# The output biases of a mixture of experts: added per expert on VectorE in place of a stage of products

### What is the reference?

```python
def _L2_ffn_ref(x, Wr, br, W1, b1, g1, be1, m1, v1, W2, b2, g2, be2, m2, v2, Wo, bo):
    ...
    w = jax.nn.softmax(feat @ Wr + br, axis=-1)
    h = jnp.einsum('bfd,edh->bfeh', x, W1) + b1
    h = jax.nn.relu(_bn(h, g1, be1, m1, v1))
    h = jnp.einsum('bfeh,ehk->bfek', h, W2) + b2
    h = jax.nn.relu(_bn(h, g2, be2, m2, v2))
    y = jnp.einsum('bfeh,ehd->bfed', h, Wo) + bo
    return jnp.einsum('bfed,fe->bfd', y, w)
```

### What was edited?

The call of `bias_out` goes. `dense_experts` loads, with each expert's weights, that expert's row of the bias, repeated over 125 partitions. VectorE adds gate times this row to `m.X` ahead of the addition of the expert's product; a new semaphore `based` orders the two and lets the buffer be loaded again. VectorE's loop is now over pairs of experts with the 25 tiles written out twice, where it was over chunks with five tiles written out.

```diff
     gates(nc, m, l, LG, coef)
     if l == 2:
-        bias_out(nc, m, l, coef, m.X[:, :], False)
         dense_experts(nc, m, XT, coef, m.X[:, :])
         return
...
+        b2 = [sb(f"b2_{k}", [B, D], F32) for k in range(2)]
...
+                    sp.dma_start(b2[k][:, :], m.a[B2S[2]][ds(e, 1), :].broadcast_to([B, D])).then_inc(w_in[k], 16)
...
                         sp.wait_ge(y_ready, (e2 * 2 + k) * NBLK - NBLK + YR)
+                        sp.wait_ge(based, (e2 * 2 + k) * NBLK - NBLK + YR)
                         load_expert(e2 * 2 + k, k)
...
-                        hold(pe, w_in[k], e2 * 48 + 48)
+                        hold(pe, w_in[k], e2 * 64 + 64)
                         expert(e2 * 2 + k, k)
...
                 v.sem_inc(y_done, YB)
-                with v.Fori(0, EXP * CH) as ec:
-                    for t in range(TU):
-                        tile = (ec % CH) * TU + t
-                        y = Y[:, ds(tile * D, D)]
-                        v.wait_ge(y_ready, ec * TU + (t + 1 + YR))
-                        v.scalar_tensor_tensor(y, psy[t % 4][:B, 0:D], coef[:, ds(tile * EXP + ec // CH, 1)], y,
-                                               ALU.mult, ALU.add).then_inc(y_done, 1)
+                v.sem_inc(based, YR)
+
+                def tile(e, k, t):
+                    y, c = Y[:, t * D:(t + 1) * D], coef[:, ds(e + t * EXP, 1)]
+                    v.scalar_tensor_tensor(y, b2[k][:, :], c, y, ALU.mult, ALU.add).then_inc(based, 1)
+                    v.wait_ge(y_ready, e * NBLK + (t + 1 + YR))
+                    v.wait_ge(based, e * NBLK + (t + 1 + YR))
+                    v.scalar_tensor_tensor(y, psy[t % TU % 4][:B, 0:D], c, y, ALU.mult, ALU.add).then_inc(y_done, 1)
+
+                with v.Fori(0, EXP // 2) as e2:
+                    for k in range(2):
+                        v.wait_ge(w_in[k], e2 * 64 + 64)
+                        for t in range(NBLK):
+                            tile(e2 * 2 + k, k, t)
```

More of the change, by code:

```diff
@@ L1955, in _ @@
                         v.tensor_tensor(y[u % 2][:, t, :], psy[n % 2][:, 0:D], b2[u % NS], ALU.add).then_inc(y_out, 1)
[L1958 to L2011, removed]
@@ L2034, in dense_experts @@
         ready1, done1, ready2, done2 = (sem(n) for n in ("ready1", "done1", "ready2", "done2"))
-        y_ready, y_done = sem("y_ready"), sem("y_done")
+        y_ready, y_done, based = sem("y_ready"), sem("y_done"), sem("based")
         scaled, steps, variances, stds = sem("scaled"), sem("steps"), sem("variances"), sem("stds")
@@ L2050, in _ @@
                         sp.wait_ge(y_ready, (e2 * 2 + k) * NBLK - NBLK + YR)
+                        sp.wait_ge(based, (e2 * 2 + k) * NBLK - NBLK + YR)
                         load_expert(e2 * 2 + k, k)
                 for k in range(2):
-                    sp.wait_ge(w_in[k], 48 * (EXP // 2))
+                    sp.wait_ge(w_in[k], 64 * (EXP // 2))
             @block.tensor
```

### Where does the old version spend its time?

One profiled execution on the slowest core, in us unless ns is written; L12 is line 12 of the kernel. 1 busy time (PEld: TensorE's weight loads), 2 busy tenths in 40 slices (PEclk: granted clock), 3 DMA queues, 4 the chain that ended last, 5 costly groups with the idle time before them and its releaser, 6 DMA issues. The chain is left out here.

```text
span 6316.6 us, 67870 instructions
## 1 busy us (share of the span) xinstructions
PE 4378.0 (69%) x19190; PEld 3307.7 (52%) x19191; DVE 3099.8 (49%) x6820; ACT 1218.5 (19%) x2674; POOL 2063.7 (33%) x2236
## 2 busy tenths in 40 slices
PE   0032749879386699989695999386999755548386
PEld 0021325468354566779684555265777544436375
DVE  9993979954503311111313878786111322267702
ACT  0002820010221021030131333101333211110022
POOL 4774001001102524647241777300000277710043
PEclk9999979979598799999797989696999755568698
DMA  2011436459132534757364777461000277746066
GB/s 101 3 24 52 193 88 191 150 177 338 38 124 69 190 101 153 229 175 252 115 217 125 214 212 214 110 229 63 17 10 10 76 212 212 205 136 217 28 213 194
DMA packets 487767, 896.29 MB, mean 142 GB/s; under 512 B 73593, under 2 KB 376268, under 8 KB 484332
## 3 DMA queue, kind: packets, MB, share of 16 engines
q1 hardware_dynamic: 388828, 678.98, 32.8%
q0 software_dynamic: 96720, 212.40, 12.2%
q10 hardware_dynamic: 1950, 1.67, 0.1%
HBM read 638.24 MB, written 254.60 MB: 141 GB/s over the span
## 5 line engine op out<-in xcount | busy, mean ns | idle before, releaser
L892 POOL DMA_INDIRECT bufa<-tablea,list x832 | 788.4, 948 | 1337.7 <-DVEq L3092 984.3
L2298 PE MATMUL acc<-bufa_exact,x_res_exact 125*128 125x500 f32 (+1 forms) x1530 | 664.3, 435 | 59.2 <-DMA bufa_exact<-by_dst 39.0
L295 POOL DMA_INDIRECT edges_sorted<-list,slots x496 | 486.4, 981 | 480.5 <-POOLq L2795 224.4
L2298 PE MATMUL acc<-bufa_exact,bufb_exact 125*128 125x500 f32 (+1 forms) x1530 | 596.9, 391 | 0.0
L3397 PE MATMUL ps<-scratch,bufa 128*125 128x264 f32 x1664 | 415.2, 414 | 157.5 <-DVE bufa L917 86.1
L3397 PEld LDWEIGHTS ps<-scratch,bufa 128*125 128x125 f32 x1664 | 333.3, 203 | 239.0 <-issue 172.4
L428 POOL DMA_INDIRECT edges<-scratch,slots x391 | 375.9, 961 | 190.1 <-issue 126.4
L1955 DVE TENSOR_TENSOR bufb<-psy,bufb 128x256 f32<-128x256 f32 x160 | 68.0, 425 | 749.6 <-PE psy L1910 749.6
L2298 PEld LDWEIGHTS acc<-bufa_exact,x_res_exact 125*128 125x128 f32 x1530 | 317.9, 208 | 137.9 <-DMA bufa_exact<-by_dst 39.1
L1910 PE MATMUL psy<-bufb,bufa 128*128 128x256 f32 x1536 | 350.8, 384 | 19.6 <-ACT bufa L1930 19.3
L2298 PEld LDWEIGHTS acc<-bufa_exact,bufb_exact 125*128 125x128 f32 x1530 | 318.6, 208 | 70.6 <-issue 30.6
(11 more groups left out here) (606 smaller groups left out, 8511.1 us busy)
## 6 DMA issues: line engine op xcount, KB each, us to landing
bufa_exact<-by_src SPq DMA_DIRECT2D x100, 1250.0 KB
passed<-bufa SPq DMA_DIRECT2D x208, 512.0 KB, 3.9
bufa<-passed SPq DMA_DIRECT2D x208, 512.0 KB, 4.4
bufa_exact<-by_dst SPq DMA_DIRECT2D x60, 1250.0 KB, 11.0
bufb<-in_L_ffn_W SPq DMA_DIRECT2D x128, 512.0 KB
by_dst<-bufa SPq DMA_DIRECT2D x100, 437.5 KB
by_src<-bufa POOLq DMA_DIRECT2D x30, 1250.0 KB
slot<-by_src SPq DMA_DIRECT2D x20, 1250.0 KB
```

The costliest lines, as they stand in the source:

```text
L295: pool.indirect_dma_start(out=m.lsorted, out_offset=bass.IndirectOffsetOnAxis(ap=m.slots[:, c:c + 1], axis=0), in_=m.list[:, c * PF:(c + 1 ...
L892: pool.indirect_dma_start(out=rows(t % RT), out_offset=None, in_=table, in_offset=bass.IndirectOffsetOnAxis(ap=lst[:, t, 0:1].bitcast(I32) ...
L2298: mm = pe.matmul(acc[i % 2][q][:, 0:wide], part[:, q * P:(q + 1) * P], ring.of(s)[:B, kk, 0:wide], start=(k == 0 and n == 0), stop=(k == N ...
```

### How fast was the old version?

| | |
|---|---|
| time, median of 3 | 6310.53 us (6310.26 to 6319.21) |
| profiled execution, its own time | 6318.41 us |
| its span in the trace | 6316.6 us |
| PE busy | 4378.0 us (69%) |
| DVE busy | 3099.8 us (49%) |
| ACT busy | 1218.5 us (19%) |
| POOL busy | 2063.7 us (33%) |

### What happened to the run time?

The kernel now needs 0.51% less time.

| | before | after |
|---|---|---|
| time, median of 4 each | 6311.7 us (6310.26 to 6319.21) | 6279.73 us (6272.9 to 6286.6) |
| profiled execution, its own time | 6318.41 us | 6286.6 us |
| its span in the trace | 6316.6 us | 6284.5 us |
| DVE busy | 3099.8 us | 3162.1 us |
| from the end of the gates to the next layer's first load | 571.72 us | 540.40 us |

The ratio of the times is 0.9949, with a 95% interval of 0.9935 to 0.9962: the kernel is half a per cent faster, 32.0 us by the medians. (A fourth run of the kernel before, at 6312.88 us, moves its median from 6310.53 to 6311.7 us.) The last line of the table is the part of the span that the change touches. It begins with the first load that is issued behind the gates (4383.28 us before, 4380.81 us after) and ends with the first load of the fourth graph layer (4955.00 and 4921.21 us), and it is 31.32 us shorter.

The account below looks back on a forecast made before the run. The prediction took the bias stage as wholly on the path and TensorE as setting the experts' pace. It summed 6310.5 - 35.6 + 1.5 to 6276 us, with a range of 6266 to 6288 us.

Parts of the forecast that it names:

- the step that called the stage wholly exposed: Third layer's feed-forward part: the bias stage ahead of the experts' loads is all on the path; removing it gives minus 35.6 us.
- The step that put VectorE's 200 new additions into its idle time: Experts' stage: 200 additions of some 0.45 us, 90 us in all, fall nearly all into VectorE's 424.0 us idle.
- the lag of a burst: Experts' stage: three outputs come 0.8 us apart, two additions need about 0.95 us; four PSUM buffers take up the lag.
- The strongest way to the other side: Experts' stage: TensorE waits for PSUM, 0.2 us on each of 200 tiles, 40 us, giving 6316 us; slower by over 0.2%: 0.02.
- The step that failed in size: Start of the experts' stage: the first expert waits for a fourth load, estimated at 0.5 to 1.5 us more.
- The last tile's addition: End of the experts' stage: only the last tile's end is delayed, by up to 0.5 us.
- the longer unrolled loop: VectorE's loop in the experts' stage: it may cost a few tenths of a us at its three turns.

### Why was the prediction right, and where one term was off?

The forecast was 6276 us, in a range of 6266 to 6288 us, and 6279.73 us was measured; before, it was 6311.7 us. The main cause of the gain is the removal of the separate stage that added the biases through TensorE, ScalarE and VectorE in turn. It stood alone in the kernel, 35.58 us from its load to the experts' first load. With only its call taken out of the kernel before, and the output biases so left out of the result, the stretch from the end of the gates to the next layer's first load fell from 571.72 to 535.84 us and the time from 6313.72 to 6277.69 us. The change itself brought the stretch to 540.40 us. So the step that called the stage wholly exposed held.

The step that put VectorE's 200 new additions into its idle time held as well. They take 476 ns each where some 450 ns were assumed; VectorE's busy time in 520 us of the experts' stage rose from 95.83 to 173.38 us, and its waiting for TensorE's outputs fell from 424.0 to 340.7 us. The time from TensorE's first product of the second layer to its last group of products was 521.81 us before and after. The four PSUM buffers did take up the lag of a burst: additions of products stand 0.98 us apart after and 0.73 to 0.86 us before, and TensorE never waited for VectorE. The strongest way to the other side, TensorE held up for PSUM, did not show.

The step that failed in size is the load of the bias row, put at 0.5 to 1.5 us on TensorE's first start because the issues are 0.4 to 0.5 us apart. In the kernel after it cost 3.91 us: TensorE started 9.35 us after the experts' first load and not 5.44 us. The estimate took a load's price to be that of its issue, as if 125 KB behind 256 KB landed just as fast. But the load has 125 rows of 1 KB that all read the same kilobyte, and the traces show it completing in five parts, on 5 of 16 DMA engines by their busy share of 3 tenths, the last 8.35 us after the experts' first load where it had a semaphore of its own. With 128 partitions in place of 125 it is 16 parts, and TensorE started after 7.03 us; with 125 different rows it started after 6.86 us. So both the few engines and the one source row seem to count, from one run each, and their shares stay open. When the row counted on a semaphore of its own, so that only VectorE waited for it, TensorE started after 5.73 us and the stretch fell to 536.83 us, 3.57 us shorter than the change as made. With the old bias stage put back ahead of the new experts, the new experts' stage by itself took 539.81 us against 536.14 us of the old one, 3.67 us more. The whole times of these kernels don't resolve such differences: 6280.7 us with the row's own semaphore and 6279.73 us without it.

Not in the sum was 0.53 us in TensorE's first products: the first eight took 4.90 us in place of 4.37 us. They begin at the lower of the two clocks, 1.2 GHz, and the granted clock rose some 4 us after TensorE's start where it had risen after some 3 us. Why it rose later isn't shown. The last tile's addition, thought up to 0.5 us late, was not late: the stage ended 3.39 us after the last group of products began and not 3.57 us, as its first addition started 0.32 us sooner after the products. No cost of the longer unrolled loop is to be seen in the 521.81 us.

For the stretch the sum is thus -35.58 + 3.91 + 0.53 - 0.18 = -31.32 us, where -34.1 us had been forecast. The other 0.7 us of the measured 32.0 us is within what stages vary by that the change doesn't touch: the point at which the changed part begins lay between 4376.2 and 4388.1 us in seven profiles, though nothing ahead of it had changed. That the time came within 4 us of the forecast is therefore in part luck: single runs of the kernel before lay between 6294.78 and 6321.76 us. A whole time can't tell 4 us here; the same stretch of two traces can, down to the 1 us by which the load itself varied.

### What carries over to other kernels?

The short stage between two meetings of all engines cost its whole length here, and its work was had for nothing inside a long stage in which the engine that does it idles. Read that engine's idle time in such a stage, and what its lag would hold up. But the load added to the stage's first wait was exposed there, though it carried 125 KB behind three of 256 KB: give such a load a semaphore of its own if its reader comes later, and don't judge it by its bytes and its issue alone, since how its rows are shared among the DMA engines and where they are read may count too. When the effect is smaller than the run-to-run variation, compare one stretch between two fixed events and make its parts add up.

### What did the runs show of the hardware that was not expected?

- A load of one 1 KB row of HBM into 125 partitions, issued as the fourth of a group, released VectorE 8.3 to 9.2 us after the first was issued (three kernels); 125 different rows did so after 6.8 us and one row into 128 partitions after 6.9 us (one kernel each). One issue of such a load held SyncE's sequencer for 2.62 us; with the same load at the same place in two other kernels it was 0.34 us each time.
- Of the additions of 125 x 256 on VectorE, one from PSUM and then one from SBUF for the next tile, start 0.40 us apart though each shows 0.48 us: neighbouring instructions on other data overlap by 0.08 us. Where the second addition reads what the first wrote, and waits for its semaphore, it starts 0.58 us later.
- How long TensorE stays at the lower clock (granted 0.50, 1.2 GHz) after an idle time varies, and not with the idle time alone: the time from its start to the second layer's first product was 5.26 and 5.32 us in the two kernels without the new load and 5.85 to 6.24 us in the five with it. The granted clock rose 3.1 and 3.2 us after TensorE's start in the two and 4.3 to 5.1 us after it in the five. The idle time before was 9.61 us for 5.26 us and 9.63 us for 6.24 us, and the reason stays open.
